# Attention and quantised feed-forward on 8 cores: one normalisation split in two, and the tail's instructions in another order

## The diff under test

`normalise(1)` becomes two instructions, each for two of the four blocks of 128 columns, and `residual_transpose(1)` waits for each half and transposes its two blocks; `x1` of the second group waits for both. On VectorE the first group's `s1` and `inv1` stand right behind its `amax1`, its `x1g` and `z` behind `divide(2, 1)`, and its scaled sum `u` behind the second group's `z`, ahead of that group's maximum. On GpSimd `x1b` of the second group comes ahead of `xs0` and waits for `z` instead of `x1`, and `b1s` also waits for the normalisation. ScalarE's and TensorE's lists get another order.

```diff
 first_bias_scaled (GpSimd):
                 pool.wait_ge(ffn_in, 16)
+                pool.wait_ge(yn_v, 3)
                 pool.wait_ge(rsw_a[0], 1)
 residual_bias (GpSimd):
-                pool.wait_ge(ffn_v[g], ffn_at(g, "x1"))
+                pool.wait_ge(ffn_v[g], ffn_at(g, ("x1", "z")[g]))
 GpSimd's list:
             first_bias_scaled()
+            residual_bias(1)
             residual_scaled(0)
-            residual_bias(1)
             residual_scaled(1)
 ScalarE's list:
             q_rows(3)
+            variance(0)
             exp(3, 2)
             exp(3, 3)
-            variance(0)
             kv_copy(3)
+            exp(3, 4)
             scales_copy(0)
-            exp(3, 4)
             exp(3, 5)
             exp(3, 6)
             exp(3, 7)
+            first_round(0)
             weight_copy(0, 0)
             weight_copy(0, 1)
             square(2)
             weight_copy(1, 0)
+            diagonal(0, 0)
             square_last()
             scales_copy(1)
             inverses_copy(0)
-            first_round(0)
-            diagonal(0, 0)
+            transposed(0, 0, 0)
+            transposed(0, 0, 1)
             variance(1)
-            transposed(0, 0, 0)
             weight_copy(1, 1)
-            transposed(0, 0, 1)
             gelu_table()
+            first_gelu()
             diagonal(1, 0)
             inverses_copy(1)
-            first_gelu()
             transposed(1, 0, 0)
+            diagonal(0, 1)
             first_round(1)
-            diagonal(0, 1)
             gelu_half(0)
             gelu_half(1)
 VectorE:
+            def normalise_half(half):
+
+                k, js, ks = "n23", slice(2 * half, 2 * half + 2), slice(4 * half, 4 * half + 4)
+                dve.wait_ge(rs_done[k], rs_at(k, "y"))
+                rows = Y[1][:, js, :, :].rearrange("p j b c -> p (j b) c")
+                dve.scalar_tensor_tensor(rows, ry[k][:, ks].rearrange("p (k a) -> p k a", a=1).broadcast_to((P, NJ, C)), 1e12, rows,
+                                         ALU.min, ALU.mult).then_inc(yn_v, 1)
 x1:
-                        dve.wait_ge(yT_t, g + 1)
+                        dve.wait_ge(yT_t, 1 + 2 * g)
 VectorE's list:
-            rsqrt("r0", "w", "seed")
-            ffn(0, "x1g")
-            rsqrt("r0", "s", "q1", "q2")
+            rsqrt("r0", "w", "seed", "s")
             head_sums(2, 1)
+            rsqrt("r0", "q1", "q2", "r", "y")
             divide(2, 1)
-            rsqrt("r0", "r", "y")
-            ffn(0, "z")
+            ffn(0, "x1g", "z")
             head_sums(2, 2)
             divide(2, 2)
-            ffn(0, "amax1")
+            ffn(0, "amax1", "s1", "inv1")
             m_sums(3)
 ...
             square_last(3)
-            ffn(0, "s1")
             rsqrt("n23", "seed", "sq", "s", "q1", "q2", "r", "y")
-            ffn(0, "inv1")
-            normalise(1)
+            normalise_half(0)
+            normalise_half(1)
             ffn(1, "x1", "nm", "x1g")
             rsqrt("r1", "w", "seed", "s", "q1", "q2", "r", "y")
-            ffn(1, "z", "amax1", "s1", "inv1")
+            ffn(1, "z")
             ffn(0, "u")
-            ffn(1, "round1_0", "round1_1")
-            ffn(0, "amax2")
+            ffn(1, "amax1", "s1", "inv1", "round1_0", "round1_1")
+            ffn(0, "amax2", "s2")
             ffn(1, "tr_0")
-            ffn(0, "s2", "inv2")
+            ffn(0, "inv2")
 TensorE:
             def residual_transpose(g):
                 x_free(pe, "residual", g)
-                pe.wait_ge(yn_v, g + 1)
-                for j in range(NJ):
-                    last = pe.transpose(X[:, j * P:(j + 1) * P], Y[g][:, j, :, :].rearrange("p b c -> p (b c)"), ident[:, :])
-                last.then_inc(yT_t, 1)
+                for half in range(1 + g):
+                    pe.wait_ge(yn_v, 1 + g + half)
+                    for j in range(2 * half, NJ if g == 0 else 2 * half + 2):
+                        last = pe.transpose(X[:, j * P:(j + 1) * P], Y[g][:, j, :, :].rearrange("p b c -> p (b c)"), ident[:, :])
+                    last.then_inc(yT_t, 1)
 TensorE's list:
+            k_row(3)
             kv(2, 1)
+            kv(2, 2)
             guard(3, 6)
             guard(3, 7)
-            k_row(3)
-            kv(2, 2)
             kv(2, 3)
 ...
             kv(3, 0)
+            weight_scales(0)
+            attend(2, 1)
             kv(3, 1)
-            attend(2, 1)
             kv(3, 2)
             kv(3, 3)
             attend(2, 2)
-            weight_scales(0)
 ...
             weight_scales(1)
-            keep_warm("tail", 3)
+            ffn_transpose(0, 0, 0)
+            keep_warm("tail", 2)
             weight_inverses(0)
             keep_warm("tail", 3)
             residual_transpose(1)
-            ffn_transpose(0, 0, 0)
-            keep_warm("tail", 2)
+            keep_warm("tail", 4)
             weight_transposes(1, 1)
             ffn_bias(0, 0, 0)
             ffn_matmul(0, 0, 0)
             weight_inverses(1)
-            keep_warm("tail", 2)
-            ffn_bias(1, 0, 1)
+            keep_warm("tail", 5)
             ffn_transpose(1, 0, 0)
             ffn_bias(1, 0, 0)
             ffn_transpose(1, 0, 1)
+            ffn_bias(1, 0, 1)
 ...
             ffn_transpose(1, 1, 0)
+            ffn_bias(1, 1, 0)
+            ffn_transpose(1, 1, 1)
             ffn_bias(1, 1, 1)
-            ffn_transpose(1, 1, 1)
-            ffn_bias(1, 1, 0)
```

## The program it belongs to

```python
x = x + attention(layernorm(x, axis=-1), ctx, ctx)   # linear attention, 8 heads of 64
x = x + ffn(layernorm(x, axis=-1))

def attention(q, k, v):                    # per sequence, 64 channels x 512 columns
    qh = softmax(Wq q, over a head's channels) * 64 ** -0.5
    kh = softmax(Wk k, over the columns)
    out = Wo (per head: (kh v^T) applied to qh) + bo
    return out / max(norm(out, over the channels), 1e-12) * g * sqrt(64)

def ffn(h):                                # rows of 512
    h = layernorm(h) * gamma + beta
    h = quant_linear(h, w1, b1)            # x and w rounded to int8 steps by row maximum / 127
    h = gelu(h)
    return quant_linear(h, w3, b3)
```

## The kernel as it stood

| | |
|---|---|
| median of 3 runs | 94.96 us |
| the profiled execution | 95.12 us, span of the slowest core 93.4 us |
| spans of the 8 cores | 92.2 to 93.4 us |
| granted TensorE clock | 0.995 to 1.0 of full speed |
| PE busy | 84.4 us (90%) |
| DVE busy | 74.1 us (79%) |
| ACT busy | 57.3 us (61%) |
| POOL busy | 52.2 us (56%) |
| chain that ended last | PE 54%, DVE 23%, DMA 6%, ACT 5%, POOL 4%, issue 4% |

### One profiled run, no edit

How to read it: one execution, slowest core, us unless ns; L and a number is a source line. 1 busy time by engine, 2 the same in 40 slices (tenths; PEclk the granted TensorE clock), 3 DMA queues, 4 the chain that set the end, 5 groups by cost and what they waited for, 6 DMA issues and landing times.

```text
span 93.4 us, 1645 instructions; the slowest of 8 cores (92.2 to 93.4 us)
## 1 busy us (share of the span) xinstructions
PE 84.4 (90%) x517; PEld 54.6 (58%) x521; DVE 74.1 (79%) x211; ACT 57.3 (61%) x122; POOL 52.2 (56%) x72
## 2 busy tenths in 40 slices
PE   4977989999999999999999999999899979778960
PEld 1322555555785477887894576588698443345440
DVE  1158999997999899984899998898477968887680
ACT  2542189799757179734976993035739766987600
POOL 6889456069800089899879136099788150049200
PEclk9999999999999999999999999999999999999999
DMA  1899996000059980000000000000000000000005
GB/s 58 239 172 240 208 291 256 0 0 7 4 200 393 260 256 14 0 11 4 0 0 0 0 0 0 7 0 0 0 0 4 0 0 0 7 0 0 0 36 189
DMA packets 2810, 6.66 MB, mean 71 GB/s; under 512 B 498, under 2 KB 1138, under 8 KB 2418
## 3 DMA queue, kind: packets, MB, share of 16 engines
q1 hardware_dynamic: 2370, 5.91, 23.0%
q10 hardware_dynamic: 432, 0.66, 2.2%
HBM read 6.04 MB, written 0.52 MB: 70 GB/s over the span
## 4 chain that ended last, share of the span: by engine, by line
PE 54%; DVE 23%; DMA 6%; ACT 5%; POOL 4%; issue 4%; SPq 1%; DVEq 0%; POOLq 0%
PE U L1144 14%; PE G L1114 12%; DMA x_rows<-x 6%; PE A L1059 6%; PE B L1097 3%; PE B L1101 3%; PE B L1098 3%; PE B L1100 3%; DVE nmk L748 3%; PE G L1126 2%; DVE x_rows L888 2%; DVE V L782 1%; DVE nmq L750 1%; POOL qS L302 1%; POOL cS L287 1%
## 5 line engine op out<-in xcount | busy, mean ns | idle before, releaser
L1144 PEld LDWEIGHTS U<-Mblk,Eq 128*128 128x128 f32 x112 | 14.2, 190 | 2.9 <-issue 1.3
L1144 PE MATMUL U<-Mblk,Eq 128*128 128x130 f32 x112 | 15.4, 280 | 0.3 <-issue 0.3
L1114 PE MATMUL G<-Ek,cT 128*65 128x512 f32 x32 | 15.5, 592 | 0.0
L477 ACT ACTIVATE Ek<-B 128x512 f32<-128x512 f32 x16 | 8.9, 593 | 4.5 <-PE B L1098 4.3
L750 DVE TENSOR_REDUCE nmq<-A 128x8 bf16<-128x512 f32 x16 | 10.4, 681 | 0.8 <-PE A L1059 0.7
L477 ACT ACTIVATE Eq<-B 128x512 f32<-128x512 f32 x16 | 8.8, 593 | 3.1 <-PE B L1101 3.1
L748 DVE TENSOR_REDUCE nmk<-A 128x1 bf16<-128x512 f32 x16 | 10.4, 674 | 0.1
L782 DVE TENSOR_TENSOR V<-U,rs 128x512 f32<-128x512 f32 x14 | 9.7, 690 | 0.5
L309 POOL TENSOR_TENSOR t<-V 128x512 f32<-128x512 f32 x6 | 7.7, 1276 | 4.2 <-DVE V L782 4.0
L1251 PE MATMUL G<-warm 128*128 128x512 bf16 x27 | 8.6, 459 | 1.3 <-DVE magic L893 1.3
L296 POOL TENSOR_SCALAR qn<-x_rows,ry_p,nmr 64x512 f32<-64x512 f32 x3 | 2.3, 761 | 11.0 <-DVE nmr L740 7.1
(11 more groups left out here) (177 smaller groups left out, 196.1 us busy)
## 6 DMA issues: line engine op xcount, KB each, us to landing
fw_raw<-w SPq DMA_DIRECT2D x1, 1024.0 KB, 7.3
c_rows<-w SPq DMA_DIRECT2D x1, 1024.0 KB, 4.7
ffn_rows<-rowsB SPq DMA_DIRECT2D x1, 1024.0 KB, 10.3
c_rows<-c SPq DMA_DIRECT2D x4, 128.0 KB, 5.6
x_rows<-x SPq DMA_DIRECT2D x4, 128.0 KB, 5.8
xr<-xg SPq DMA_DIRECT2D x2, 256.0 KB, 5.6
cT<-ctxT SPq DMA_DIRECT2D x1, 390.0 KB, 5.6
wk_raw<-wk ACTq DMA_DIRECT2D x1, 256.0 KB, 3.1
```

Source lines behind the costliest of these rows:

```text
L477: act.activation(dst, B[n % 2][:, :], ACT.Exp).then_inc(exp_a, 1)
L1114: last = pe.matmul(G[0:KK, :], cT[:, b, j, :], Ek[b % 2][:, j, :], start=j == 0, stop=j == NJ - 1)
L1144: last = pe.matmul(bank[:, q * UW:q * UW + MW], Eq[b][:, q, j * P:(j + 1) * P], Mblk[b % 2][:, q, :], start=True, stop=True)
```

## Expected

TensorE was taken to bound the kernel up to about 70 us, and from 74 us one chain through VectorE, short TensorE bursts and ScalarE. What was left, 0.4 to 0.5 us, gave 94.96 less 0.5, 94.46 us, range 93.9 to 95.0.

## Timing with the edit

New time over old: 0.9973, so close to no change.

The changed kernel takes 0.9973 of the time of before (95% interval 0.9961 to 0.9985; medians 94.85 and 95.22 us of 20 runs each): 0.27% faster, 0.26 us of 95.22, with an interval from 0.14 to 0.37 us. The ratio leaves out the slower runs, one after and two before, that took over 2 us longer, so it does not equal the quotient of the two medians. The likeliest case had been a gain of 0.5 us; 94.85 us lies inside the range that was given, and so does 94.70 us, the forecast's base of 94.96 less 0.26.

The account below looks back on a forecast made before the run.

Parts of the forecast that it names:

- The likeliest case: Whole kernel: 94.46 us, 0.5 us under 94.96; chances 0.50 faster by over 0.5%, 0.38 within 0.5%, 0.12 slower.
- the forecast's base of 94.96: Whole kernel: the time in us from which the forecast subtracted its 0.5 us gain.
- the last products: End of the kernel: products running back to back, through which the remaining 0.4 to 0.5 us was to pass.
- The first group's scale and inverse: VectorE: moved ahead of the last divisions, where it had gaps, freeing at least the 0.07 us of the inverse.
- VectorE's copy and the diagonal ahead of the first group's second rounding: Ahead of ScalarE's second rounding, which had waited 0.82 us for the inverse: claimed to cost about 0.2 us.
- The split: Second group's normalisation in halves: two of four transposes run under the second half, an estimated gain of 0.2 us.
- The second group's z 0.27 us earlier: VectorE chain: z was to end about 0.27 us earlier, and the second group's rounding to start 0.27 us earlier.
- same total: Second group after z: scaled sum, maximum and inverse take the same total as before; the first group's 0.75 us sum only moves.
- The first group's second maximum 0.6 us earlier: VectorE: GELU starts over a microsecond earlier, its 0.31 us wait goes, and the maximum starts about 0.6 us earlier.
- The slower outcome that was feared: Stretch 58 to 66 us: gamma product beside GpSimd may pay 0.8 us, delaying two divisions, for 95.5 us; slower 0.12.

## Review

### Why the size was wrong and the direction right

**The main cause.** The change made the kernel 0.26 us faster (ratio 0.9973), and at the end this is the worth of splitting the second group's normalisation. Tails are told here as distances inside one core, from the start of VectorE's first pairwise head sum of the last sequence to the start of the first group's scaled output `f`, behind which nothing changed. With the split alone in the old order that tail took 17.43 us; with the whole change 17.42, before 17.64. All the reorderings together came to nothing: one of them cost 0.16 us and the rest gave 0.17 us (17.43 against 17.26 with the costly one moved).

**The steps that failed.** The prediction counted a gain for each part and let 0.4 to 0.5 us pass through the last products. Three terms of that were wrong. The first group's scale and inverse, moved ahead, were to free 0.07 us and cost 0.16. VectorE's copy and the diagonal ahead of the first group's second rounding were put at 0.2 us together and took 0.51, all that the earlier maximum had gained. And the first group's rounding, along which the gain was followed, does not set the end: the second group's GELU does, which gained 0.24 us. By the prediction's own terms the second group's rounding was only 0.27 us earlier, so where the two groups meet no more than that should have been counted; that the measured 0.26 us comes so near to it is luck, as the second group's `z` was in fact only 0.07 us earlier.

**The split: right.** It was put at 0.2 us, two of four transposes running under the second half. The distance from the start of the normalisation to that of `x1` went from 1.51 to 1.29 us; with the normalisation put back whole, it was 1.50 and the output 0.24 us later. The gain reaches the end undiminished, since everything behind hangs on `x1`.

**The first group's scale and inverse moved ahead: wrong, in sign.** The prediction said that they went to a place where VectorE had gaps and freed at least 0.07 us. They freed about 0.01 us: with the two gone from between the norm's steps, VectorE waited for its own results instead (head sum to normalisation is 3.84 us with them in a place that costs nothing, and 3.85 before). And the gap of 0.28 us that the kernel before had ahead of the reciprocal `m_sums(3)` was no longer there: TensorE's new order starts the product for `divide(2, 2)` 0.44 us later, and that division comes 0.24 us later (5.67 us behind the start of `divide(2, 0)`, before 5.43); with VectorE's old order it came as late (5.66), waiting for TensorE. So the two instructions delayed the division behind them, `divide(2, 3)`. VectorE had slack (1.6 us of idle time right after), but GpSimd, which starts its head sums on that division, had only about 0.1 us. The division came 0.24 us late, GpSimd still ran about 0.15 us late at the last block, VectorE's first head sum had to wait for it and took 0.65 us instead of 0.51, and the norms began 0.15 us later. With the two instructions moved past that division, into the 1.6 us of idle time, the head sum took 0.51 us again and the output came 0.16 us earlier. Whether they would have cost nothing in their new place with TensorE's old order was not tried.

**The second group's z 0.27 us earlier: 0.07 us.** That is the split's 0.22 less the 0.15 just told. From there to the rounding the prediction's "same total" held (2.48 before and 2.43 us after).

**The first group's second maximum 0.6 us earlier: nearly right, but worth 0.2 us.** It starts 0.50 us earlier, and VectorE's wait of 0.31 us for the first group's GELU is gone, as forecast. With the first group's scaled sum put back behind the second group's inverse, and its GELU back behind the second diagonal, the wait was back, yet the output was only 0.19 us later. The prediction followed that gain along the first group's second rounding. Of the 0.50 us, VectorE's copy between scale and inverse, which waits for TensorE's transposes, left 0.29 at the inverse, and the diagonal that now goes first left nothing at the rounding (13.12 us behind the head sum, before 13.11). Nor was that path the gate: with the rounding put ahead of its diagonal, it started 0.31 us earlier and the output moved by nothing. The first group's transposed values are copied by ScalarE behind the second group's GELU halves, and the product waits for that copy. So both groups hang on that GELU; in both kernels and the six variants tried the output starts 3.52 to 3.56 us behind it.

**What the GELU waits for.** It needs ScalarE free, and the second group's first scaled sum. Before, ScalarE held it: it came at 14.12 us, back to back behind a rounding and a diagonal, and 0.72 us behind the start of the scaled sum (13.40). After, ScalarE could have begun about 0.05 us sooner, and the GELU came at 13.88, 0.52 us behind the scaled sum (13.36); it kept that 0.52 in each of the four variants that leave the first group's scaled sum ahead, the one with the other order on ScalarE among them. So the scaled sum is the gate now, and it had gained only 0.04 us. The traces show why. Before, it started 0.86 us behind VectorE's copy of the second group's transposes, which stood behind the late maximum. That copy is now 0.12 us earlier (12.42 us, before 12.54), but TensorE's product starts 0.19 us later (12.63, before 12.44), and the scaled sum stands 0.73 us behind it. In TensorE's new order one bias product stands between the two transposes and the other behind them; before, one ran ahead of both. That it is this order and not the second group's later inverse (2.23 us behind its `z`, before 1.69) shows with the scaled sum put back: the diagonal came at 10.36 us, and the first bias product still only at 11.57 (before 10.98). The bias products in their old places were not tried by themselves.

**The slower outcome that was feared.** The prediction feared that the gamma product beside GpSimd, at 58 to 66 us, would pay 0.8 us and delay two divisions, for 95.5 us. The stretch did have its collision: `z` took 1.64 us (before 1.59) and GpSimd's first sum 1.64 instead of 1.27. The gamma product took 0.74 us, its usual time (it was GpSimd's sum that waited), and its place made no difference at the end: with VectorE's old order there, GpSimd's sum was back at 1.26 us and the output at the same 17.42 us. `divide(2, 2)` was late by the same 0.23 to 0.24 us either way, as it then waited for TensorE.

**How VectorE and GpSimd block each other.** In all kernels and cores the head sum ended 0.27 to 0.29 us after the end of GpSimd's sum that began before it, whether that made it 0.51 or 0.65 us long, and the first group's `z` ended 0.54 to 0.56 us after the end of GpSimd's sum (62.63 and 62.08 us before, 62.84 and 62.29 after). The Trainium skill, "SBUF — State Buffer", section "Who interferes with whom", says that a VectorE instruction with two inputs in SBUF contends with a GpSimd instruction that reads SBUF, and that the one issued second waits for the first; the trace agrees, since both inputs of these operations lie in SBUF, while the second group's scaled sums, with one input in PSUM, were issued at 84.90 us in the midst of GpSimd's products (83.46 to 86.08) and took 0.92 us for the two, the same as at 89.70 us with GpSimd idle.

### What to carry to other kernels

An instruction moved off the critical chain needs a gap that still exists in the new order, and the slack to look at is that of the engine which waits for the delayed one: here TensorE's new order had taken the gap of 0.28 us, VectorE could spare 1.6 us, GpSimd behind it 0.1 us. A gain upstream is worth the least of the gains of the paths that meet later; follow each list of instructions past the meeting point, as a copy that stands behind another group's GELU ties two paths that look separate. Splitting a producer and its consumers in two, where the whole tail hung on them, passed through entirely here (0.22 us at `x1`, 0.21 at the output, with nothing else changed).

### What the hardware showed that was not expected

A delay of 0.24 us at GpSimd's start is enough to change the length of a VectorE instruction 5 us later, because every sum after it runs back to back. Two dependent chains of tiny VectorE instructions interleaved cost almost nothing: taking `s1` and `inv1` out from between the steps of the rsqrt saved 0.01 us of their 0.13 us in the chain of waits, as each step of 128 x 8 elements holds the next for about 0.2 us by itself (starts at 74.32, 74.53, 74.73 and 74.93 us in the changed kernel).
